# Rotary attention: one row-maximum instruction over two neighbouring score banks

### What does this kernel compute?

```python
q, kv = split(x @ Wq), split(x @ Wkv)          # (b * H, n, 8)
q, kv = _apply_rotary(freqs, q) * SCALE, _apply_rotary(freqs, kv)
att = jnp.einsum('bmd,bnd->bmn', q, kv)
attn = jax.nn.softmax(att, axis=-1)            # needs the maximum of each row of 1024 scores
out = jnp.einsum('bij,bjd->bid', attn, kv)
```

### What was edited?

Where two successive places of the list are both `s1`, and the first of them uses bank 0 (so the second uses bank 1, its neighbour in PSUM), one `reduce_max` reads both banks as 128 x 2 x 512, writes two columns, waits for both matmuls and then counts `d_left` up by two. The bank 6 maximum stays an instruction by itself, as do those beside an `os` or `bo`. The columns of `MX` are laid out in the order of the list, and the read of them in `negated_maxima` is permuted to match.

```diff
-        MX = BIG[:, 23808:23936].rearrange("p (b i a c) -> p b i a c", b=2, i=NI, a=HG)
+        MX = BIG[:, 23808:23936]
...
+        def d_pair(n):
+            return PS[:, 0:2 * BANK].rearrange("p (o s) -> p o s", o=2)
+
+        def max_column(e):
+            _, u, i, h, c = e
+            return 64 * (u % 2) + 8 * i + 4 * (h // 2) + 2 * c + h % 2
+
+        D_ORDER = sorted(D_AT, key=lambda e: D_AT[e])
+
+        def paired(n):
+            if n % 3 != 0 or n + 1 >= len(D_ORDER):
+                return False
+            a, b = D_ORDER[n], D_ORDER[n + 1]
+            return a[0] == b[0] == "s1" and max_column(b) == max_column(a) + 1
...
-                    nc.vector.tensor_reduce(NM[:, i0:i0 + GROUP], MX[:, u % 2, i0:i0 + GROUP], AX.X, ALU.max,
-                                            negate=True).then_inc(nm_ready, 1)
+                    lo = 64 * (u % 2) + 8 * i0
+                    nc.vector.tensor_reduce(NM[:, i0:i0 + GROUP].rearrange("p i (r k) -> p (i r) k", r=2),
+                                            MX[:, lo:lo + 8 * GROUP].rearrange("p (n c k) -> p n k c", c=2, k=2), AX.X,
+                                            ALU.max, negate=True).then_inc(nm_ready, 1)
...
-                        dve.wait_ge(d_full, n + 1)
-                        nc.vector.reduce_max(MX[:, u % 2, i, h, c:c + 1], d_bank(n), AX.X).then_inc(d_left, 1)
+                        m = max_column(e)
+                        if paired(n):
+
+                            dve.wait_ge(d_full, n + 2)
+                            nc.vector.reduce_max(MX[:, m:m + 2], d_pair(n), AX.X).then_inc(d_left, 2)
+                        elif not (n > 0 and paired(n - 1)):
+                            dve.wait_ge(d_full, n + 1)
+                            nc.vector.reduce_max(MX[:, m:m + 1], d_bank(n), AX.X).then_inc(d_left, 1)
```

### What does the profiler show before the change?

How to read it: one execution, slowest core, us unless ns; L and a number is a source line. 1 busy time by engine, 2 the same in 40 slices (tenths; PEclk the granted TensorE clock), 3 DMA queues, 4 the chain that set the end, 5 groups by cost and what they waited for, 6 DMA issues and landing times. The chain is left out here.

```text
span 1139.6 us, 19001 instructions
## 1 busy us (share of the span) xinstructions
PE 994.4 (87%) x6123; PEld 585.2 (51%) x6123; DVE 839.6 (74%) x2086; ACT 704.3 (62%) x1244; POOL 524.9 (46%) x818
## 2 busy tenths in 40 slices
PE   6988999997899998677999999999999846688878
PEld 4467888755678876453222222232222235566656
DVE  5665765526676655999899999989999569687562
ACT  3657876634578774243488888878897822454343
POOL 1155654404566442464556637874541334503331
PEclk9989999997999999897599999999999978899979
DMA  6734221503342202000000001111110000000001
GB/s 189 238 138 145 77 91 55 190 32 111 112 141 83 74 1 70 0 2 0 1 2 1 1 20 38 49 46 56 38 41 17 1 27 0 1 1 1 1 0 38
DMA packets 50408, 60.56 MB, mean 53 GB/s; under 512 B 2154, under 2 KB 46098, under 8 KB 49812
## 3 DMA queue, kind: packets, MB, share of 16 engines
q1 hardware_dynamic: 50324, 59.51, 16.1%
HBM read 40.56 MB, written 18.94 MB: 52 GB/s over the span
## 5 line engine op out<-in xcount | busy, mean ns | idle before, releaser
L2174 DVE TENSOR_REDUCE BIG<-PS 128x1 f32<-128x512 f32 x512 | 319.3, 684 | 22.8 <-PE PS L1115 21.3
L1621 ACT ACTIVATE MID<-PS 128x1024 f32<-128x1024 f32 x193 | 192.0, 1025 | 36.5 <-PE PS L1125 34.8
L1115 PE MATMUL PS<-MID 64*128 64x512 bf16 x512 | 165.8, 405 | 6.8 <-DVE BIG L2174 2.7
L1125 PE MATMUL PS<-MID 64*128 64x512 bf16 x512 | 125.6, 386 | 2.8 <-ACT MID L1621 2.1
L1115 PEld LDWEIGHTS PS<-MID 64*128 64x128 bf16 x512 | 38.3, 94 | 172.5 <-DVE BIG L2174 149.4
L1139 PE MATMUL PS<-MID,BIG 128*32 128x512 f32 x772 | 114.3, 608 | 0.2
L859 PEld LDWEIGHTS PS<-BIG,MID 128*128 128x128 f32 x832 | 97.3, 192 | 6.4 <-issue 3.8
L830 PE MATMUL PS<-BIG,XNT 128*128 (+4 forms) x256 | 100.0, 513 | 0.0
L2401 POOL TENSOR_TENSOR MID<-MID 128x256 f32<-128x256 f32 x64 | 51.0, 797 | 105.3 <-ACT MID L1451 97.8
L859 PE MATMUL PS<-BIG,MID 128*128 (+1 forms) x832 | 98.1, 275 | 0.0
L1469 ACT COPY MID<-PS 128x512 f32<-128x512 f32 (+3 forms) x128 | 58.0, 506 | 51.1 <-PE PS L849 51.1
(11 more groups left out here) (331 smaller groups left out, 2243.6 us busy)
## 6 DMA issues: line engine op xcount, KB each, us to landing
skew<-MID SPq DMA_DIRECT2D x16, 1024.0 KB, 4.8
MID<-skew SPq DMA_DIRECT2D x16, 1024.0 KB, 5.4
BIG<-sums SPq DMA_DIRECT2D x2, 2048.0 KB, 11.8
MT<-in_L_ffn_up_weights SPq DMA_DIRECT2D x5, 512.0 KB, 3.6
NW<-in_L_ffn_down_weights SPq DMA_DIRECT2D x5, 512.0 KB, 3.7
BIG<-sums SPq DMA_DIRECT2D x4, 512.0 KB, 4.7
BIG<-sums SPq DMA_DIRECT2D x2, 1024.0 KB, 7.4
NW<-in_L_ffn_up_weights SPq DMA_DIRECT2D x4, 512.0 KB, 3.5
```

Of the source, the lines that this page charges most:

```text
L1115: mm(d_bank(D_AT[e]), Q1T[u % 2][rows, h // 2, P * i:P * i + P], KT[u % 2][rows, h // 2, BANK * c:BANK * c + BANK], start=True, stop=True) ...
L1125: last = mm(slot[:, BANK * k:BANK * k + BANK], KT[u % 2][rows, r, P * j:P * j + P], Q2T[rows, r, BANK * c:BANK * c + BANK], start=True, st ...
L1621: nc.scalar.activation(PSLOT[n % NP], slot, ACT.Exp).then_inc(a_left, 1)
L2174: nc.vector.reduce_max(MX[:, u % 2, i, h, c:c + 1], d_bank(n), AX.X).then_inc(d_left, 1)
```

### What were the times without the change?

| | before |
|---|---|
| time, median of 3 runs | 1145.56 us (1142.42 to 1145.87) |
| profiled execution, its own time | 1141.37 us |
| its span in the trace | 1139.6 us |
| TensorE matmul (PE) busy | 994.4 us, 87% |
| VectorE (DVE) busy | 839.6 us, 74% |
| ScalarE (ACT) busy | 704.3 us, 62% |
| GpSimd (POOL) busy | 524.9 us, 46% |
| mean granted TensorE clock | 0.946 |

### What happened to the run time?

The kernel now needs 5.4% more time.

| | before | after |
|---|---|---|
| time, median of four executions | 1145.7 us | 1205.3 us |
| ratio to before | 1 | 1.0538, 95% interval 1.0514 to 1.0562 |
| span of the profiled execution | 1139.6 us | 1202.6 us |
| first to last maximum of scores | 531.7 to 884.4 us, 352.7 us | 532.5 to 945.3 us, 412.8 us |
| idle of VectorE before these maxima | 22.8 us | 71.2 + 15.6 = 86.8 us |

The kernel became 5.4% slower. (Every ratio here is estimated from all executions, so it is not quite the quotient of the medians, 1.052.) The spans differ by 63.0 us, and 60.1 us of that lie between the first and the last maximum of scores. VectorE's idle before the maxima grew by 64.0 us.

What follows compares the result with a forecast made beforehand. The prediction took VectorE's score maxima to bound rotary attention. Its terms, -25 (saving) + 43 (value products) + 5 (short waits) - 10 (idle absorbed) = +13 us on 1145.56, gave 1158.6 us; it predicted 1158 us, range 1136 to 1178.

Steps and rivals of the forecast that it cites:

- What bounds the stage: Rotary attention, about 550 to 900 us: bound by VectorE, one 684 ns maximum per score bank, 512 of them; bank order matters.
- The direction and its mechanism: Slower, chance 0.63: TensorE works in order, so a value product between banks 0 and 1 leaves VectorE idle about 1.0 us.
- The saving, forecast as 25 us: VectorE's score maxima: a pair takes 1.22 us instead of 1.37; about 165 pairs save 25 us on the path.
- the 0.15 us by which a maximum's duration exceeds its elements' time: VectorE's maxima: 0.15 us fixed per maximum besides some 1.05 ns per element.
- The idle at value products, forecast as 43 times 1.0 us: Some 43 of 128 value products fall between banks 0 and 1; VectorE idles about 1.0 us at each: 43 us.
- The 0.1 us taken from release to the next score matmul: First part of bank 1's refill after release at a value product: 0.1 + 0.2 + 1.0 + 0.4 = 1.7 us.
- Short waits in the other cycles cost perhaps 5 us: VectorE's waits in bank cycles without a value product between banks 0 and 1: perhaps 5 us added.
- the 0.2 us that the prediction put between adjacent scores: On TensorE, two adjacent score matmuls start 0.2 us apart and take 0.39 us, which just fits bank 6's 0.68 us maximum.
- Idle absorbed, forecast as 10 us: Of the present 22.8 us of VectorE idle before score maxima, perhaps 10 us are absorbed.
- Its other side: TensorE already past most value products when the pair ends, only some 10 seen: 1131 us; chance of faster 0.27.

### Why the prediction missed

The main cause of the measured outcome: a paired maximum starts only when banks 0 and 1 are both full and gives both back together, while TensorE, working in the order of its list, has other work between the two score matmuls that fill them. VectorE's idle before the maxima grew from 22.8 to 86.8 us, and the kernel went from 1145.7 to 1205.3 us. With two narrow maxima in place of the wide one, but the same common start and release, the kernel took 1204.91 us; with the wide one kept and only the two score matmuls of each pair put next to each other, it took 1155.24 us (the kernel before took 1140.88 us beside both).

Three kinds of work stand between two score matmuls: a value product (the exponentials times the values), a second-pass product (the scores computed again, with the maxima subtracted), or transposes.

- **What bounds the stage: right as far as the runs show.** It was said to be VectorE's maxima, with an order of banks that matters. Before the change VectorE was busy 329.1 of the 352.7 us from the first to the last maximum, and 60.1 of the 63.0 us by which the spans differ lie there. But no run shows that less work on VectorE alone shortens the stage: with the same common start and release, wide maxima made it 9.8 us less busy than narrow ones, and the ratios were 1.0538 and 1.0557, within their uncertainty.
- **The direction and its mechanism: right.** The prediction said that TensorE works in order and that what stands between the matmuls of banks 0 and 1 would be seen as idle of VectorE. A pair with a value product in between shows exactly this, 1.27 us of idle.
- **The saving, forecast as 25 us: wrong.** The duration of a paired maximum was forecast rightly, 1.22 us. But the prediction took the 0.15 us by which a maximum's duration exceeds its elements' time as the cost of an instruction. Successive maxima overlap: they last 684 ns but start every 598 ns. A pair saves 0.055 us, 163 of them 9 us. The page of the kernel before had it: 512 x 684 ns are 350 us, while the group's busy time was 319.3 us. VectorE's busy time fell by only 5.5 of these 9 us: a maximum followed by idle overlaps no other, and more of them are followed by idle after the change.
- **The idle at value products, forecast as 43 times 1.0 us: near, by two errors that cancel in part.** Of the 128 value products 36 stand between bank 0 and bank 1 in the list, and 10 of those beside a bank that belongs to no pair. The 26 others cost 1.26 to 1.49 us each, 34.4 us in all. The value product starts 0.32 us behind the first score, not 0.2, the maximum of bank 6, the third of the rotation, covers 0.60 us and not 0.68, and VectorE takes another 0.10 us to start after the end of the second score. The 0.1 us taken from release to the next score matmul, for which no row was given, is 0.06 us where it was read (618.77 to 618.83).
- **"Short waits in the other cycles cost perhaps 5 us": the step that failed most, a term sized too small.** They cost 36.8 us: 18.2 us at 63 second-pass products, 15.3 us at 17 transposes, 3.3 us at adjacent scores. The prediction let 0.68 us of the bank 6 maximum cover everything but value products. But that maximum starts 0.08 us before the pair ends, so it covers 0.60 us, and release (0.06), refill (0.39) and start (0.10) already take 0.55 us of that. So work in between is seen at nearly its full length: 0.21 us in the median for a second-pass product, 0.78 to 0.83 for transposes. With the value products alone moved away the kernel still took 1175.58 us, where the kernel before took 1144.05 us. Nor is there the 0.2 us that the prediction put between adjacent scores: in the kernel after, with nothing in between, the two start 0.0 us apart in the median.
- **Idle absorbed, forecast as 10 us: about right.** Before the maxima that are not paired 15.6 us are left of 22.8, so 7.2 us are gone.

With the terms as measured between the first and the last maximum, the sum is -5.5 (VectorE's busy time) + 34.4 (value products) + 36.8 (other work in between) - 7.2 (absorbed) + 1.6 (idle outside the maxima) = +60.1 us. The forecast had -25 + 43 + 5 - 10 = +13 us. Its other side, that TensorE would be past most value products when a pair ends, did not occur: all 26 were seen.

### What carries over to other kernels?

Merging two consumers' instructions over two buffers also merges the buffers: with three in rotation, the producer gets two back at once and must refill both while the consumer works on the third alone. Before such a merge, list what the producer has to do, in its own order, between filling the first and the second of them; each such piece is paid in full beyond the slack of the third, and there was next to none here: the third covered 0.60 us, and a refill with nothing in between took 0.55 us of it. And take the cost of an instruction in a dense row (one that follows another without idle) from the distance of starts, not from its duration: busy time of the group divided by its count (here 319.3 us / 512 = 624 ns) hints at it at once.

The Trainium skill, "Perfetto Trace Analysis", section "Optimizing Scalar/DVE Operations", says that grouping into larger operations can help throughput where the engine is saturated, and that where it is not but causes bubbles on others, breaking instructions up lets work be completed sooner. Here VectorE was 94% busy from 650 to 700 us and grouping did not help: it opened idle on both sides of the banks. The part that cost is the common start and release, not the size of the instruction: with both kept, the narrow maxima gave a ratio of 1.0557 and the wide ones 1.0538.

### What did the runs show of the hardware that was not expected?

- A maximum over 512 PSUM elements advances VectorE's row by 598 ns and one over 1024 by 1.14 us, though they last 684 and 1222 ns. From the two starts, some 1.06 ns are per element and only some 0.06 us per instruction.
- TensorE's second score of a pair starts 0.0 us behind the first in the median where nothing stands between them (up to 0.42 us), 0.23 us behind with a second-pass product in between, but 1.31 us with a value product: 0.32 us to its start and 1.00 us for it. The Trainium skill, "TensorEngine Tiling (Array Packing)", section "Key Properties", says that a change of tiling mode drains TensorE; the trace agrees with that, as the score works on 64 rows, the value product on 32 columns, and the latter starts 0.32 us behind a score whose modelled duration is 0.39 us, while a second score can start 0.0 us behind.
- The common start of two maxima alone costs 2.6%, their common release alone 3.2%, and both together 5.4 to 5.6%, so the two nearly add up here.
